# Expert rows scaled and summed by an accumulating indirect store, and a last stage that reads the sums

**Profiler page.** The page is one execution under the profiler, slowest core; times in us unless marked ns, Lnnn a source line. Parts: engine busy times, 40 slices in busy tenths (PEclk is TensorE's granted clock), DMA queues, the critical chain, the costliest instruction groups (busy, mean ns, idle before and its releaser), DMA issues. The chain is left out here.

```text
span 1112.4 us, 23294 instructions
## 1 busy us (share of the span) xinstructions
PE 1060.0 (95%) x8071; PEld 1014.4 (91%) x8071; DVE 859.4 (77%) x2229; ACT 550.0 (49%) x1218; POOL 212.4 (19%) x265
## 2 busy tenths in 40 slices
PE   7999999999999999999649999999999999999868
PEld 6889999899999999998549999999999999999858
DVE  6878777777776776666638888888888888888568
ACT  3434444433434343444316656656656666666334
POOL 1001111110111111011211212222222212222270
PEclk9999999999999999999969999999999999999979
DMA  3212111110111101001667666676676666676566
GB/s 101 78 44 63 62 54 58 44 53 24 54 48 39 39 29 44 20 30 40 154 154 233 221 239 225 224 247 218 216 252 220 219 245 220 211 251 221 168 227 228
DMA packets 117346, 153.39 MB, mean 138 GB/s; under 512 B 14940, under 2 KB 99102, under 8 KB 117280
## 3 DMA queue, kind: packets, MB, share of 16 engines
q1 hardware_dynamic: 110464, 135.71, 37.9%
q0 software_dynamic: 6816, 16.83, 4.2%
HBM read 123.85 MB, written 30.49 MB: 139 GB/s over the span
## 5 line engine op out<-in xcount | busy, mean ns | idle before, releaser
L1088 ACT ACTIVATE mid<-ps_h,b1s 128x256 f32<-128x256 f32 x312 | 132.5, 481 | 167.7 <-PE ps_h L41 163.3
L1054 POOL DMA_INDIRECT expert_rows<-esb,eidx x78 | 78.4, 1005 | 364.4 <-DVE esb L1203 343.4
L533 ACT ACTIVATE scores<-scores,negm 128x512 f32<-128x512 f32 (+2 forms) x144 | 98.8, 687 | 79.9 <-DVE negm L814 79.9
L808 DVE CUSTOM_DVE_ANT_0 scores<-ps_s,causal 128x512 f32<-128x512 f32 (+2 forms) x144 | 93.0, 646 | 38.1 <-PE ps_s L41 25.5
L1189 DVE CAST midTh<-mid 128x512 fp32r<-128x512 f32 x156 | 72.6, 466 | 54.4 <-ACT mid L1088 54.4
L1191 DVE TENSOR_TENSOR midTl<-mid,midTh 128x512 fp32r<-128x512 f32 x156 | 109.6, 703 | 5.3
L486 POOL DMA_INDIRECT routed_rows<-trow,slot x64 | 62.8, 982 | 238.2 <-DVE slot L892 211.9
L39 PE MATMUL ps_e<-w20h,midTh 128*128 128x256 f32 x320 | 92.0, 288 | 0.0
L39 PE MATMUL ps_h<-xrTh,w10h 128*128 128x256 f32 x320 | 90.6, 283 | 1.4 <-DVE xrTl L1182 1.4
L41 PE MATMUL ps_e<-w20h,midTl 128*128 128x256 f32 x320 | 90.6, 283 | 0.0
L40 PE MATMUL ps_e<-w20l,midTh 128*128 128x256 f32 x320 | 90.5, 283 | 0.0
(11 more groups left out here) (240 smaller groups left out, 3564.0 us busy)
## 6 DMA issues: line engine op xcount, KB each, us to landing
scores<-in_L_ffn_W_dram SPq DMA_DIRECT2D x40, 1024.0 KB, 7.5
w1r<-in_L_ffn_W_dram SPq DMA_DIRECT2D x19, 1024.0 KB, 5.1
w2r<-in_L_ffn_W_dram SPq DMA_DIRECT2D x19, 1024.0 KB
xr<-routed_rows SPq DMA_DIRECT2D x39, 257.0 KB, 2.7
yt<-expert_rows SPq DMA_DIRECT2D x16, 512.0 KB, 5.8
b2s<-in_L_ffn_b_dram SPq DMA_DIRECT2D x39, 128.0 KB, 3.0
xn<-in_L_attn_x_dram SPq DMA_DIRECT2D x16, 256.0 KB, 2.8
xres<-in_L_attn_x_dram SPq DMA_DIRECT2D x32, 128.0 KB, 2.6
```

Of the source, the lines that this page charges most:

```text
L533: nc.scalar.activation(p, p, ACT.Exp, bias=negm[:, i:i + 1], scale=SCALE, accum_out=lsum[:, i, c:c + 1]).then_inc(exp_done, 1)
L808: dve.tensor_tensor_reduce(scores[:, g % NS, 0:w], ps_s[g % 2][:, 0:w], mask, 1.0, NEG, ALU.add, ALU.max, mxs[:, i, c:c + 1]).then_inc(sco ...
L1054: pool.indirect_dma_start(yk, bass.IndirectOffsetOnAxis(ap=eidx[p][:, s:s + 1], axis=0), esb[p][:, s, :], None, bounds_check=K2 * S - 1, o ...
L1088: r = nc.scalar.activation(mid[:, h, :], ps_h[q % 2][:, k * TS:(k + 1) * TS], ACT.Relu, bias=b1s[p][:, h:h + 1])
```

**Starting point.**

| What | Value |
|---|---|
| time, median of 3 runs | 1116.85 us (1116.28 to 1117.39) |
| the profiled execution: its own time, its span | 1114.45 us, 1112.4 us |
| granted TensorE clock over the span | 0.983 of full |
| 600 to 1060 us, in the expert stage: busy PE, DVE, ACT, POOL | 452.67, 387.92, 281.86, 106.89 of 460 us |
| 1085 to 1112 us, in the last stage: busy PE, DVE, ACT | 24.01, 23.38, 13.28 of 27 us |
| first load of the last stage issued | 1060.98 us |
| additions of the output bias in the last stage (POOL) | 16, from 1061.08 us, in 21.87 us |

**Task.**

```python
x = x + attention(layernorm(x))                      # S = 4096, D = 256
t = layernorm(x) @ W_in + b_in
probs = softmax(t @ W_gate + b_gate)                 # 8 experts
topv, topi = top_k(probs, 2); topv = topv / sum(topv)
mid  = relu(t @ W1[e] + b1[e])                       # 256 -> 1024
eout = mid @ W2[e] + b2[e]                           # 1024 -> 256
moe  = sum over the two chosen e of topv * eout
out  = x + moe @ W_out + b_out
```

**Patch.** The routing weight goes along with each routed row, in one more column. The target row becomes the token's number, the same for both choices. In the expert stage ScalarE multiplies a tile's result rows by the weights (`scale`), inside the next tile's work, after the third of its four relu groups. GpSimd then stores the rows with an indirect store that adds to what is in DRAM (`expert_sum`, zeroed during attention), and waits for the tile before to have landed. Unused slots point at rows behind the sums. GpSimd also takes over the loads of W_out, the bias and the attention's result, and the additions of the bias, one piece after each tile's store. The last stage loads one row per token, and its weighing falls away. SyncE's `load` of the expert stage stays as it was.

```diff
-    ROW = D + 1
-    NOWHERE = 1.0e6
+    ROW = D + 2
+    PADS = TS + P
...
-    yk = nc.dram_tensor("expert_rows", [K2 * S, D], F32).ap()
+    acc = nc.dram_tensor("expert_sum", [S + PADS, D], F32).ap()
...
+                        if i == 4:
+                            for at, n in ((0, S // P), (S, PADS // P)):
+                                sp.dma_start(acc[at:at + n * P, :].rearrange("(p a) d -> p a d", p=P),
+                                             trow[:, 0, 0, 0:D].unsqueeze(1).to_broadcast([P, n, D])).then_inc(acc_zeroed, 16)
...
-                        dve.tensor_copy(route_w[:, tiles, 0], gr[:, at])
-                        link(dve, dve.tensor_tensor(route_w[:, tiles, 1], gr[:, at], ge[:, at], ALU.mult))
+                        dve.tensor_copy(trow[:, at, 0, D + 1], gr[:, at])
+                        dve.tensor_tensor(trow[:, at, 1, D + 1], gr[:, at], ge[:, at], ALU.mult)
...
-                sp.dma_start(wor[:], W_out.rearrange("(c p) n -> p c n", p=P)).then_inc(wo_in, 16)
-                sp.dma_start(bo[:], rows_bcast(b_out, P)).then_inc(wo_in, 16)
-                for g in range(NT // XG):
-                    sp.dma_start(xall[:, g * XG:(g + 1) * XG, :], x2d[g * XG * P:(g + 1) * XG * P, :].rearrange(
-                        "(t p) d -> p t d", p=P)).then_inc(xall_in, 16)
...
-                def store(t, p, head):
-                    if not head:
-                        pool.wait_ge(e_stored[p], 32 * half(t))
+                def store(t, p):
+                    if t >= 2:
+                        pool.wait_ge(e_scaled, t - 1)
+                        pool.wait_ge(e_stored, 32 * (t - 1))
                     pool.wait_ge(in_x[p], 16 * (half(t) + 1))
+                    pool.tensor_copy(wrow[p][:], xr[p][:, :, D + 1])
                     pool.tensor_copy(eidx[p][:], xr[p][:, :, D]).then_inc(idx_done, 1)
                     pool.wait_ge(idx_done, t + 1)
-                    pool.wait_ge(e_out, t + 1)
+                    pool.wait_ge(e_scaled, t + 1)
+                    if t >= 1:
+                        pool.wait_ge(e_stored, 32 * t)
                     for s in range(2):
                         pool.indirect_dma_start(
-                            yk, bass.IndirectOffsetOnAxis(ap=eidx[p][:, s:s + 1], axis=0), esb[p][:, s, :], None,
-                            bounds_check=K2 * S - 1, oob_is_err=False).then_inc(e_stored[p], 16)
+                            acc, bass.IndirectOffsetOnAxis(ap=eidx[p][:, s:s + 1], axis=0), esb[p][:, s, :], None,
+                            bounds_check=S + PADS - 1, compute_op=ALU.add).then_inc(e_stored, 16)
+                def residual(t):
+                    if t == 2:
+                        pool.dma_start(wor[:], W_out.rearrange("(c p) n -> p c n", p=P)).then_inc(wo_in, 16)
+                        pool.dma_start(bo[:], rows_bcast(b_out, P)).then_inc(bo_in, 16)
+                    elif 3 <= t < 3 + NH // XG:
+                        g = t - 3
+                        pool.dma_start(xall[:, g * XG:(g + 1) * XG, :], x2d[g * XG * TS:(g + 1) * XG * TS, :].rearrange(
+                            "(h p t) d -> p h (t d)", p=P, t=2)).then_inc(xall_in[g], 16)
+                    elif 10 <= t < 10 + NH:
+                        h = t - 10
+                        if h == 0:
+                            pool.wait_ge(bo_in, 16)
+                        if h % XG == 0:
+                            pool.wait_ge(xall_in[h // XG], 16)
+                        xt = xall[:, h, :].rearrange("p (t d) -> p t d", d=D)
+                        pool.tensor_tensor(xt, xt, bo[:].unsqueeze(1).to_broadcast([P, 2, D]),
+                                           ALU.add).then_inc(xb_done, 1)
                 for t in range(NTILES):
-                    store(t, t % 2, t < 2)
-                for p in range(2):
-                    pool.wait_ge(e_stored[p], 32 * ((NTILES - p + 1) // 2))
+                    store(t, t % 2)
+                    residual(t)
+                pool.wait_ge(e_stored, 32 * NTILES)
...
+                def scale(t, p):
+                    act.wait_ge(idx_done, t + 1)
+                    act.wait_ge(e_out, t + 1)
+                    for s in range(2):
+                        r = nc.scalar.activation(esb[p][:, s, :], esb[p][:, s, :], ACT.Copy, scale=wrow[p][:, s:s + 1])
+                    r.then_inc(e_scaled, 1)
+                def tile(t, p, first, last):
...
+                        if not first and q == DC:
+                            scale(t - 1, 1 - p)
...
-                        dve.wait_ge(e_stored[p], 32 * half(t))
+                        dve.wait_ge(e_stored, 32 * (t - 1))
...
-                def load(h):
-                    if h >= NB:
-                        sp.wait_ge(moe_done, h - NB + 1)
-                    sp.dma_start(yt[h % NB][:].rearrange("p t k d -> p t (k d)"),
-                                 yk[h * 4 * P:(h + 1) * 4 * P, :].rearrange(
-                                     "(t p k) d -> p t (k d)", p=P, k=K2)).then_inc(y_in[h % NB], 16)
-                for h in range(NB):
-                    load(h)
+                for h in range(NH):
+                    sp.dma_start(moe[h][:], rows_of(acc, h)).then_inc(moe_in[h], 16)
...
-                def weigh(h):
-                    act.wait_ge(y_in[h % NB], 16 * (h // NB + 1))
-                    if h >= NR:
-                        act.wait_ge(moe_done, h - NR + 1)
-                    for t in range(2):
-                        last = nc.scalar.activation(part[h % NR][:, t, :], yt[h % NB][:, t, 0, :], ACT.Copy,
-                                                    scale=route_w[:, 2 * h + t, 0:1])
-                    last.then_inc(part_done, 1)
-                weigh(0)
-                weigh(1)
...
-                        pe.wait_ge(moe_done, h + 1)
+                        pe.wait_ge(moe_in[h], 16)
...
-                def weigh(h):
-                    b = h % NB
-                    if h >= NR:
-                        dve.wait_ge(mt_full, h - NR + 1)
-                    dve.wait_ge(part_done, h + 1)
-                    for t in range(2):
-                        last = dve.scalar_tensor_tensor(moe[h % NR][:, t, :], yt[b][:, t, 1, :],
-                                                        route_w[:, 2 * h + t, 1:2], part[h % NR][:, t, :],
-                                                        ALU.mult, ALU.add)
-                    last.then_inc(moe_done, 1)
```

More of the change, by code:

```diff
@@ L229, in build_kernel @@
         ident = sbk("ident", [P, P], F32)
-        route_w = sbk("route_w", [P, NT, K2], F32)
         tile_row = sbk("tile_row", [1, NTILES], I32)
@@ L259, in build_kernel @@
             PT = [[sb(f"PT{p}{k}", [P, CH], F32R) for k in "hl"] for p in range(2)]
-            xn = [sb(f"xn{p}", [P, 2, D], F32) for p in range(2)]
+            xn_all = sb("xn", [P, 2, 2, D], F32)
+            xn = [xn_all[:, p] for p in range(2)]
+            pad = xn_all[:].rearrange("p a t d -> p (a t d)")[:, 0:PADS // P * ROW].rearrange("p (a d) -> p a d", d=ROW)
             xres = [sb(f"xres{p}", [P, D], F32) for p in range(2)]
@@ L268, in build_kernel @@
             Wi = [sb(f"Wi{k}", [P, DC, GW], F32R) for k in "hl"]
-            pad = sb("pad", [P, ROW], F32)
+            pad_i = sb("pad_i", [P, PADS // P], I32)
             b1_rows = sb("b1_rows", [P, P], F32)
@@ L359, in build_kernel @@
             padded = sem("padded")
+            acc_zeroed = sem("acc_zeroed")
+            pad_ready = sem("pad_ready")
             b1_in = sem("b1_in")
@@ L370, in load_x @@
                 def load_x(h):
-                    sp.dma_start(xn[h % 2][:], x[h * 2 * P:(h + 1) * 2 * P, :].rearrange(
+                    sp.dma_start(xn[h % 2], x[h * 2 * P:(h + 1) * 2 * P, :].rearrange(
                         "(t p) d -> p t d", p=P)).then_inc(x_ld[h % 2], 16)
@@ L408, in _ @@
                     elif it == ("place", NH - 1, 0):
+                        sp.wait_ge(pad_ready, 1)
                         sp.wait_ge(counted, 1)
@@ L416, in _ @@
                             sp.dma_start(xs[bass.ds(r, TS + P), :].rearrange("(p a) d -> p a d", p=P),
-                                         pad[:].unsqueeze(1).to_broadcast([P, TS // P + 1, ROW])).then_inc(padded, 16)
+                                         pad).then_inc(padded, 16)
                         sp.dma_start(xs[E * REGION:E * REGION + TS, :].rearrange("(p a) d -> p a d", p=P),
-                                     pad[:].unsqueeze(1).to_broadcast([P, TS // P, ROW])).then_inc(padded, 16)
+                                     pad[:, 0:TS // P, :]).then_inc(padded, 16)
                     elif it[0] == "ld2":
@@ L435, in _ @@
                 sp.wait_ge(b1_stored, 16)
+                sp.wait_ge(acc_zeroed, 32)
             @block.gpsimd
@@ L460, in _ @@
                                    pattern=[[-1, E], [1, E]], channel_multiplier=0).then_inc(consts, 1)
-                pool.iota(target_i[:], pattern=[[2 * P, NT], [1, K2]], base=0,
```

(102 more changed lines are left out.)

**Effect.** Change in run time: +16.1%.

The changed kernel takes 1298.14 us (1289.88 to 1302.04) beside 1116.70 us for the kernel before: a ratio of 1.1615, 95% interval 1.1578 to 1.1652, or 181 us more. The prediction had 1245 us (1180 to 1295) and slower at 0.92: the way is right, the size too small.

A forecast was written before the change was run, and what follows sets the result against it. TensorE was taken to bound the expert stage while weights come in time. Late weights 107, bias additions 22, loads 10, last stage minus 8 made 131 us, taken as 128: 1245 us, range 1180 to 1295.

The forecast's parts named there:

- What bounds the stage: Expert stage: TensorE, busy 452.67 of 460 us, sets the pace only while every tile's weights come in time.
- the lateness does not heal: Expert stage: the next load shifts along with TensorE's stall, so 2.9 us recur in 37 tiles, 107 us.
- The lateness of each tile: Expert stage: load about 6.2 us later, 3.3 us to spare, so weights 2.9 us late per tile, 107 us.
- The bias additions: GpSimd, expert stage: additions of 1.4 us each between store and copy in 16 tiles, 22 us more.
- the extra loads: Expert stage: four 1 MB loads of the attention's result compete with weights, estimated 10 us more.
- stalled tiles: Expert stage: stalled tiles may absorb part of the additions, so 128 us was taken instead of 131.
- The last stage: Last stage: 16 weighings of 0.87 us fall away, 14 us, of which TensorE leaves about 8 us gained.

**Why the prediction had the mechanism right and the size too small.**

**The main cause, outright.** The expert stage loads a tile's weights as soon as GpSimd has copied the target rows of the tile two before. The change put that copy, in GpSimd's in-order queue, behind a store that waits for ScalarE's scaling, and the scaling, in ScalarE's in-order queue, behind its wait for the next tile's weights. So each load waits for the load before it to have landed and been worked on. With the copy moved ahead of that store, to behind the store of one tile earlier, and everything else of the change kept, the kernel took 1105.55 us instead of 1298.14: 192.6 us are the held-back load, and the rest of the change saves 10.6 us against the kernel before (1116.17 us beside it). The Trainium skill, on the page "PSUM — Partial Sum Buffer", section "Engine vs sequencer instructions", says that the queues of ScalarE, VectorE and GpSimd are strictly first in, first out. The trace agrees: SyncE waited 437.9 us for a copy of about 1 us whose data had long been there.

**What bounds the stage, and that the lateness does not heal: right.** The prediction said that the stage keeps its pace only while weights come in time, that SyncE's load follows GpSimd's copy, and that a stalled tile makes the next load late by as much. SyncE waited 437.9 us for the copy, in 36 tiles, where it had waited 53.1 us. With one thing added to the kernel before, a wait of the store for the next tile's fourth relu group, it took 1231.95 us (one execution), 115.8 us more.

**The lateness of each tile: the step that failed.** The prediction moved the old sequence of store, copy and load 4.9 us back as it was, added 1.3 us for handing over and a second copy, and took off 3.3 us to spare: 2.9 us late in each tile, 107 us in 37 tiles. It took the adding store at the duration of the overwriting one, so the adding was put at nothing, without a reason. In the changed kernel the store begins at 1161.57 and the load at 1167.23, 5.66 us later; before, they were 4.04 us apart (812.39 and 816.43). The adding is most of the difference: with an overwriting store in the changed kernel, order and waits kept, the time was 1255.72 us (one execution), so adding costs 42.4 us, 1.15 us in each of 37 tiles, and only because the copy stands behind it. The whole loop measured 15.94 us in a plain tile, one with neither a bias addition nor an extra load behind its store: 4.0 us over the old period, 11.98 us, where the prediction had 2.9. Over 37 tiles the difference, 1.1 us, is some 40 us of the 53 us that it fell short. With the overwriting store nine plain tiles late in the stage took 14.83 us from store to store (median), about the 14.9 us that the predicted lateness gives.

**The bias additions and the extra loads: right in kind, too small.** Predicted were 1.4 us in each of 16 tiles, 22 us, and 10 us for four loads of 1 MB; no row stood behind the 10 us. From store to store the tiles with an addition took 17.84 us on average (17.24 to 19.24), those with such a load 18.74 to 20.10 us, and plain ones late in the stage about 16 us: some 30 us for the additions and 14 us for the loads. An addition took 1.85 us of GpSimd here (1.30 us with the overwriting store), where it had taken 1.37 us in the last stage of the kernel before. Nor did stalled tiles absorb any of it, for which the prediction had taken 3 us off. Where the copy no longer stands behind them, a tile with an addition takes 12.30 us instead of 11.94.

**The last stage: the size about right, in part by luck.** Predicted were 8 us less, from VectorE's weighings that fall away; from its first load to the end it is 41.85 us instead of 51.42. But once the stage runs evenly, a pair of row blocks takes 1.87 us (results at 1269.78 and 1271.65) where it took 1.99 us (1085.74 and 1087.73): some 2 us in 16 pairs. Most of the gain lies at the start of the stage, where in the kernel before a weighing took 2.3 to 3.0 us while GpSimd was adding the bias, instead of 0.87 us later, as in this line of VectorE's timeline before:

```profile
1076.20 2.96 DVE L1339 SCALAR_TENSOR_TENSOR moe<-yt,route_w,part 128x256 f32<-128x256 f32 x2
```

The change takes the weighings away and these additions out of the stage. No run parts the two.

**TensorE's idle time and its clock: no term of the sum.** It is tempting to add up TensorE's side of the profile: 137 us idle before the relu, 60 us more busy time at a lower clock, less 10.6, which gives the 186.5 us by which the span grew. The sum comes out, but the second term is no cause. With multiplications of no use that kept TensorE busy during most of its wait, the granted clock rose from 0.933 to 0.980 and the time stayed at 1301.08 us: TensorE has time to spare beside a loop that runs through loads, ScalarE and GpSimd. The Trainium skill, on the page "TensorE: Matmul & The Clock Gate", section "Why this matters for your kernels", advises against idle gaps between bursts of multiplications, as the clock falls back after them. The fall is there in this trace (a granted clock of 0.50 after a wait of 3.68 us), but avoiding most of it gave nothing here.

**The cut of the loop.** With the scaling put after the first relu group, before ScalarE waits for weights, and the copy left behind the adding store, the kernel took 1156.78 us, 141 us less. ScalarE's wait for the weights, 142.7 us in 36 tiles before this move, fell to 10.1 us in 10 tiles, so this loop no longer set the pace. The move also takes two splits and two relu groups, 3.34 us, out of the way to the store, so this run does not tell whether the cut or the shorter way did it.

**What to carry to other kernels.**

Look for what releases the prefetch, and treat any wait put ahead of it in an in-order queue as a step of the loop from load to load; if that loop leads back through the wait for the load itself, its steps add up and set the period, however idle the engines are. Here no engine was busy for more than 86% of the span. Add up the loop with the durations of the new instructions, not of those that they replace. What an engine outside the loop loses in idle time or clock is a symptom: before it is taken as a cost, fill the gap and see whether the time moves.

**What the runs showed of the hardware.**

The adding indirect store keeps GpSimd for 1.93 us (median of 78) where the overwriting one, in the same kernel, took 1.00 us, and lands 4.1 us after issue instead of 2.4 us (medians); with the copy moved ahead of it, it landed after 6.2 us. The Trainium skill, on the page "DMA: Bandwidth & Descriptors", section "SWDGE vs HWDGE vs iDMA", says that a DMA that accumulates is issued by GpSimd alone, which makes the descriptors in software. In the traces both stores go out from GpSimd, so that alone does not make the difference between them. What the adding store does in its longer time these runs do not show.

After a wait of 3.68 us TensorE came back at half its clock: TensorE's timeline in the changed kernel, around the wait of one tile.

```profile
1154.02 0.28 PE L41 MATMUL ps_h<-xrTh,w11l 128*128 128x256 f32 x1
1154.14 0.28 PE L39 MATMUL ps_h<-xrTh,w11h 128*128 128x256 f32 x1
...
1154.38 0.28 PE L41 MATMUL ps_h<-xrTh,w11l 128*128 128x256 f32 x1
1158.34 0.58 PE L39 MATMUL ps_h<-xrTh,w11h 128*128 128x256 f32 x1 [3.68 <-ACT mid L1132]
1158.72 0.41 PE L40 MATMUL ps_h<-xrTl,w11h 128*128 128x256 f32 x1
1158.93 0.41 PE L41 MATMUL ps_h<-xrTh,w11l 128*128 128x256 f32 x1
```

Before the wait the multiplications start 0.12 us apart (1154.02, 1154.14), after it 0.21 us (1158.72, 1158.93). The granted clock was 1.00 from 1150.0 to 1154.4 us and 0.50 from 1158.3 to 1162.0: of the two levels, 2.4 and 1.2 GHz, first the one and then the other. As the run with the filled gap shows, this can be plain in the records and still be worth nothing in time.
